# Deep attention: score products of even and odd heads, alternated behind a lead of three head pairs

## What was changed

`scores` handles both halves in one call. It lays the even mask, issues the products of the first three pairs of even heads, waits for bank 7 and lays the odd mask. Then the remaining five pairs of even heads alternate, product by product, with the first five pairs of odd heads, and the last three pairs of odd heads come alone. The even half counts `d_sim` at its last product, within the alternation's end, and the odd half at its own last product. The products themselves, their number and their operands stay the same.

```diff
--- before.py
+++ after.py
@@ -797,6 +797,7 @@
         BEFORE = 8
         AFTER_A = 2
         NG = T // GT
+        LEAD = 3
 
         def wait_from_one(eng, s, value):
 
@@ -1038,27 +1039,43 @@
                     ins = nc.tensor.transpose(banks(0, 2)[:, c * P:(c + 1) * P], D_qk[:, 0, c * P:(c + 1) * P], ident[:, :])
                 ins.then_inc(d_qT_ps, 1)
 
-            def scores(l, n, e):
+            def scores(l, n):
 
                 m = T * l + n
-                if e == 0:
-                    pe.wait_ge(d_kT, m + 1)
-                    pe.wait_ge(d_qT, m + 1)
-                    if n:
-                        pe.wait_ge(d_carry, m)
+                mask = mask_win[:, n % TB:n % TB + 1, :]
+
+                def products(e, pairs):
+                    at = slice(64 * e, 64 * e + 64)
+                    for c in pairs:
+                        for w in range(NQ):
+                            yield nc.tensor.matmul(ps[WIN * w:WIN * w + WIN, 6 + e, 64 * c:64 * c + 64],
+                                                   D_qT[at, c, WIN * w:WIN * w + WIN], D_kT[at, n % 2, c, WIN * w:WIN * w + 2 * WIN],
+                                                   start=False, stop=(c == PAIRS - 1))
+
+                def mask_products(e):
+                    nc.tensor.matmul(ps[:, 6 + e, :], identb[:, :], mask.to_broadcast([P, PAIRS, 2 * WIN]), start=True, stop=False)
+
+                pe.wait_ge(d_kT, m + 1)
+                pe.wait_ge(d_qT, m + 1)
                 if n:
-                    pe.wait_ge(d_pT, 2 * m - 1 + e)
+                    pe.wait_ge(d_carry, m)
+                    pe.wait_ge(d_pT, 2 * m - 1)
                 else:
-                    pe.wait_ge(e_xs if e else e_x2, NG * l + 1)
-                mask = mask_win[:, n % TB:n % TB + 1, :]
-                at = slice(64 * e, 64 * e + 64)
-                nc.tensor.matmul(ps[:, 6 + e, :], identb[:, :], mask.to_broadcast([P, PAIRS, 2 * WIN]), start=True, stop=False)
-                for c in range(PAIRS):
-                    for w in range(NQ):
-                        ins = nc.tensor.matmul(ps[WIN * w:WIN * w + WIN, 6 + e, 64 * c:64 * c + 64],
-                                               D_qT[at, c, WIN * w:WIN * w + WIN], D_kT[at, n % 2, c, WIN * w:WIN * w + 2 * WIN],
-                                               start=False, stop=(c == PAIRS - 1))
-                ins.then_inc(d_sim, 1)
+                    pe.wait_ge(e_x2, NG * l + 1)
+                mask_products(0)
+                for ins in products(0, range(LEAD)):
+                    pass
+                if n:
+                    pe.wait_ge(d_pT, 2 * m)
+                else:
+                    pe.wait_ge(e_xs, NG * l + 1)
+                mask_products(1)
+                for even, odd in zip(products(0, range(LEAD, PAIRS)), products(1, range(PAIRS - LEAD))):
+                    pass
+                even.then_inc(d_sim, 1)
+                for odd in products(1, range(PAIRS - LEAD, PAIRS)):
+                    pass
+                odd.then_inc(d_sim, 1)
 
             def turn_p(l, n, e):
 
@@ -1149,8 +1166,7 @@
             with pe.Fori(0, DEPTH) as l:
                 def step(k):
 
-                    scores(l, k, 0)
-                    scores(l, k, 1)
+                    scores(l, k)
                     project_queries(l, k + 1, 0)
                     if k:
                         values(l, k - 1, (0,))
@@ -1171,8 +1187,7 @@
 
                 for k in range(T - 1):
                     step(k)
-                scores(l, T - 1, 0)
-                scores(l, T - 1, 1)
+                scores(l, T - 1)
                 values(l, T - 2)
                 group_back(l, 0)
                 turn_p(l, T - 1, 0)
```

## The computation

```python
for i in range(DEPTH):                       # 6 layers
    x = attn_layer(shift_tokens(x), Wqkv[i], q_scale[i], k_scale[i], Wo[i]) + x
    x = ffn_layer(shift_tokens(x), ...) + x

# attn_layer: project, normalise q and k per head, rotate, then per head and window
sim = jnp.einsum('bhwie,bhwje->bhwij', bq, bk2) * QK_SCALE
sim = jnp.where(mask, -jnp.finfo(sim.dtype).max, sim)
attn = jax.nn.softmax(sim, -1)
out = jnp.einsum('bhwij,bhwje->bhwie', attn, bv2)
```

## The kernel as it stood

| what | before |
|---|---|
| median of three executions | 4625.67 us |
| the profiled execution: its time, its span | 4631.98 us, 4630.2 us |
| TensorE busy | 4285.4 us, 93% |
| VectorE busy | 3690.3 us, 80% |
| ScalarE busy | 3307.1 us, 71% |
| GpSimd busy | 2155.5 us, 47% |
| TensorE busy from 1920 to 2100 us, per 20 us | 19.91 to 19.96 us |
| start of two successive query powers (L939, GpSimd) | 2008.28 and 2023.38 us |

### Its profile

The page is one execution under the profiler, slowest core; times in us unless marked ns, Lnnn a source line. Parts: engine busy times, 40 slices in busy tenths (PEclk is TensorE's granted clock), DMA queues, the critical chain, the costliest instruction groups (busy, mean ns, idle before and its releaser), DMA issues.

```text
span 4630.2 us, 166550 instructions
## 1 busy us (share of the span) xinstructions
PE 4285.4 (93%) x68635; PEld 2983.8 (64%) x68635; DVE 3690.3 (80%) x6994; ACT 3307.1 (71%) x9579; POOL 2155.5 (47%) x914
## 2 busy tenths in 40 slices
PE   5999997767999999999999999999999999999995
PEld 4888874444666666666566665666666666566663
DVE  5777776567999779897799977989779897698975
ACT  3666653336888668887688876888768887688872
POOL 0000001005666446664476644766447674466642
PEclk9999997998999999999999999999999999999997
DMA  1000000002322213232132321223212322132331
GB/s 58 1 2 1 2 8 12 0 2 59 80 75 76 71 43 79 72 80 71 43 78 73 80 71 43 76 75 77 74 41 75 78 75 76 38 76 71 78 82 49
DMA packets 222940, 257.47 MB, mean 56 GB/s; under 512 B 92550, under 2 KB 121248, under 8 KB 221024
## 3 DMA queue, kind: packets, MB, share of 16 engines
q1 hardware_dynamic: 218016, 244.64, 20.2%
q10 hardware_dynamic: 4160, 2.10, 0.2%
HBM read 27.59 MB, written 4.19 MB: 7 GB/s over the span
## 4 chain that ended last, share of the span: by engine, by line
PE 48%; POOL 14%; DVE 10%; issue 9%; ACT 2%; DMA 0%; POOLq 0%; ACTq 0%; DVEq 0%
PE ps L994 15%; PE ps L1089 6%; PE ps L1058 5%; PE ps L1100 5%; POOL arena L939 4%; POOL arena L934 4%; POOL arena L943 3%; PE ps L1032 3%; PE ps L1128 2%; PE ps L1118 2%; PE ps L1119 2%; PE ps L1068 2%; PE ps L1038 2%; DVE arena L1383 2%; DVE arena L1368 2%
## 5 line engine op out<-in xcount | busy, mean ns | idle before, releaser
L1250 ACT ACTIVATE arena<-ps,arena 128x64 f32<-128x64 f32 x3072 | 1197.4, 419 | 303.0 <-DVE arena L1397 302.9
L994 PE MATMUL ps<-Wqkv,XS 128*128 128x512 f32 x2320 | 1190.3, 624 | 22.3 <-ACT arena L1238 11.4
L947 POOL TENSOR_TENSOR arena<-arena 128x1024 f32<-128x1024 f32 x193 | 454.0, 2352 | 893.5 <-DVE arena L1368 893.5
L1250 ACT ACTIVATION_READ_ACCUMULATOR arena<-ps,arena 128x1 f32 x3072 | 674.6, 220 | 0.0
L939 POOL TENSOR_TENSOR arena<-arena,half 128x16 f32<-128x16 f32 x193 | 564.3, 2924 | 70.8 <-ACT arena L1250 33.8
L1089 PEld LDWEIGHTS ps<-arena 64*64 64x64 f32 x24576 | 399.6, 135 | 297.2 <-issue 296.1
L934 POOL TENSOR_TENSOR arena<-arena,half 128x16 f32<-128x16 f32 x194 | 562.6, 2900 | 29.9 <-DVE arena L1377 29.9
L994 PEld LDWEIGHTS ps<-Wqkv,XS 128*128 128x128 f32 x2320 | 377.6, 193 | 263.9 <-issue 221.8
L1374 DVE TENSOR_REDUCE floored<-arena 128x16 f32<-128x1024 f32 x387 | 469.6, 1213 | 43.8 <-ACT arena L1222 43.7
L943 POOL TENSOR_TENSOR arena<-arena 128x1024 f32<-128x1024 f32 x193 | 453.8, 2351 | 96.9 <-DVE arena L1368 96.9
L1222 ACT ACTIVATE arena<-ps 128x1024 f32<-128x1024 f32 x387 | 408.8, 1056 | 97.8 <-PE ps L994 97.5
(11 more groups left out here) (170 smaller groups left out, 7700.2 us busy)
## 6 DMA issues: line engine op xcount, KB each, us to landing
arena<-arena SPq DMA_DIRECT2D x1158, 128.0 KB
arena<-arena SPq DMA_DIRECT2D x770, 64.0 KB, 2.0
Wqkv<-in_L_ffn_Wqkv SPq DMA_DIRECT2D x7, 1536.0 KB, 6.0
XT<-X SPq DMA_DIRECT2D x48, 128.0 KB
XT<-X SPq DMA_DIRECT2D x48, 127.0 KB
Wo<-in_L_ffn_Wo SPq DMA_DIRECT2D x7, 512.0 KB, 4.0
W<-in_L_ffn_W SPq DMA_DIRECT2D x7, 341.0 KB
X<-in_L_attn_x SPq DMA_DIRECT2D x4, 512.0 KB, 6.1
```

The lines of the kernel that those rows point to most:

```text
L947: nc.gpsimd.tensor_tensor(out=D_qk[:, 0, :], in0=D_t1[:, 0, :], in1=D_t2[:, 0, :], op=ALU.add).then_inc(d_q, 1)
L994: return nc.tensor.matmul(ps[:, 2 * j + c, :], XS[:, t * P:t * P + P], Wqkv[:, at], start=True, stop=True)
L1250: ins = nc.scalar.activation(D_p[:, 64 * at:64 * at + 64], ps[:, 6 + e, 64 * c:64 * c + 64], ACT.Exp, bias=D_bias[:, at:at + 1], scale=D_r ...
```

## Measured

The edit hardly moved the run time (+0.38%).

The changed kernel took 4639.12 us (median of 20 executions, 4628.49 to 4649.14), the kernel before 4619.65 us (median of 20, 4609.57 to 4631.16). The ratio is 1.0038, with a 95% interval of 1.003 to 1.0046: the change made the kernel slower by about 18 us by this ratio (the two medians differ by 19.5 us). The forecast was 4622 us, with a difference of at most 0.2% as the likeliest outcome; the time lies in the range of 4596 to 4680 us, on the slow side of it.

A forecast was written before the change was run, and what follows sets the result against it. Mid-layer steps of 15.10 us were held by waits over GpSimd, VectorE and ScalarE, with the scores off that chain. 186 steps times zero, less some 3 us at the layers' edges, gave 4622 us, range 4596 to 4680 us.

The forecast's parts named there:

- TensorE is not what holds a regular mid-layer step: Mid-layer: the chain of waits runs over GpSimd, VectorE and ScalarE; the step stays 15.10 us, TensorE gains only about 0.6 us idle.
- alternation runs at 7.5 ns per record: Scores on TensorE: 80 alternated records at 7.5 ns, an estimate, half of 14.7, take 0.60 us.
- The terms that the prediction names: Even half's readiness: loads from 2011.02, lead 0.35 us, odd mask with gap 0.41, alternation 0.60; ready near 2012.55, before 2012.84.
- twice as fast: Alternated score records at 7.5 ns instead of 14.7: 0.60 us, even half ready ahead of VectorE's row maximum at 2012.84.
- not faster at all: Strongest counter-case: alternation takes 1.18 us, even half and ScalarE about 0.3 us late; 186 steps give 56 us, 4682 us.
- 186 steps change by nothing: Steps keep 15.10 us because the even half is ready in time: 186 steps times zero.
- a few steps at the layers' edges gain 0.1 us each: Layer edges, where TensorE bounds: perhaps a few steps gain 0.1 us each, some 3 us in all.
- the even bias might meet GpSimd's add: If the even half is late, its bias, at 2013.55, nears the add at 2014.06; the odd bias there took 2.03 us, not 0.17.

## Review

### Why the prediction was wrong

**The main cause.** The change made the even half's count arrive 0.71 us later (3.68 to 4.39 us after the start of GpSimd's query power), and VectorE, which wants it at 4.56 us, is now released at 4.59. With a late count alone, all products in their old order (row maximum at 4.66 us), the kernel took 4638.41 us, 1.0035 times the kernel before; the change made it 1.0038. And where three odd pairs were left out, which removes most of TensorE's stalls (gaps with nothing to wait for that the trace shows), alternation with the late count still cost 0.5% against the old order (0.9971 against 0.9921). That lateness costs time is shown. That it is the larger part of the change's 18 us is not: a second cost, TensorE's stalls behind its faster scores, acts beside it, as the next paragraphs show.

**That TensorE is not what holds a regular mid-layer step** was right. Loads of the scores ended 0.29 us earlier (5.03 to 4.74 us), TensorE was busy 44 us less in all, and the median step stayed at 15.10 us. With 0.35 us of products per tile simply left out, regular steps (tiles 3 to 12, 16 to 25, 29 and 30 of each layer) stayed at 15.10 us too. It was not right of all steps: in that kernel six irregular steps of every layer (tiles 13 to 15 and 26 to 28) fell to 15.10 us, 28 us in all against the profile before, and the whole took 0.9921. These are the steps in which 24 of the 34 stalls of the kernel before lie.

**That alternation runs at 7.5 ns per record** is the step that failed. It was half of the sequential 14.7 ns, and measured were 10.7 ns, so that the alternated stretch took 0.86 us instead of 0.60. By the assumed figure the even half would have been ready 0.3 us before VectorE wanted it. By the measured one it is ready 0.03 us after: not late enough to lengthen a quiet step, but with nothing left to absorb a delay. The terms that the prediction names add up to 2012.38 us, not to the 2012.55 that it gives; the other 0.17 us, the way from the last load to a count that VectorE can act on, it did not name, and 0.20 us was measured for it. The prediction had named both ends, twice as fast and not faster at all (0.3 us late, 4682 us), and put no price on the point between, where the median step is unchanged and the disturbed ones pay.

**That 186 steps change by nothing** failed with it. Of 132 regular steps 44 were longer than 15.12 us, before 7. Above 15.10 us each, these 132 steps add up to 7.4 us, before to 1.2 us. Of the 7.4 us, 1.3 lie in 17 steps whose row maximum alone was late and 6.0 in 23 steps in which TensorE stalled, with or without a late row maximum; before, one regular step had a stall.

**That a few steps at the layers' edges gain 0.1 us each** found no support. There VectorE sits idle until the even half is ready, so the even half's delay counts and not TensorE's total: in all six last tiles the row maximum began 2.17 us after the even mask instead of 1.48. What reaches the step's end is less clear. From the mask to the residual addition the six tiles took 10.80 us in the mean before and 10.92 after, and a stall of 1.0 to 1.9 us in each of them can hide the 0.69 us. The shortest such stretches of all kernels were 9.2 us where the last tile had the old order and count, and 9.9 us where it had the change's. With the late count in the tiles 0, 1 and 31 alone the ratio was 1.0013, interval 0.9995 to 1.003.

**That the even bias might meet GpSimd's add** did not happen: it began 5.31 us after the query power's start (5.27 before), and the add at 5.74 us.

**What the change did besides.** In the value products, which follow the scores, stalls of TensorE rose from 16 to 44, and to 88 with a lead of one pair instead of three, where the whole ratio was 1.0159. Nearly all of TensorE's stalls (32 of 34 before, 63 of 66 in the change, 117 of 118 with one pair of lead) end 1.1 to 1.7 us after a packet of the instruction queue has ended, where 9% would by chance: TensorE, which now goes through the scores faster, more often stands still for its next instructions. With the odd mask cut, so that the even half was in time in mid-layer, the alternated kernel still took 1.0040 and the sequential one 1.0021. This points to a cost of the alternation itself of about 0.2%, but the intervals overlap, and why the sequential one came out above 1 stays open.

**How the 18 us divide** is open. The kernel with the late count alone had 0.07 us more lateness than the change, worth about 10 us, so lateness of the change's own size should cost some 6 us by it (an estimate: 1.0035 of 4620 us is 16 us, less 10). The alternation's own 0.2% would be 9 us. The kernels with fewer odd products, however, put 0.5% on lateness and alternation with hardly a stall, most of it at the layers' edges. Single profiles of one kernel differ too much at the edges (920 to 933 us summed over kernels with and without late counts) to settle it.

### What to carry to other kernels

When a producer's half-way signal is moved to speed up the whole, compare the signal with the moment its consumer is free, and ask for a margin, not for equality: a signal 0.7 us early has room for a hiccup of its producer, and one at zero passes it on (without any stall, row maxima up to 0.15 us late and steps up to 15.22 us long instead of 15.10). Alternating two groups delays the first group's end by the second group's share unless the overlap is perfect, so price it with a measured rate or keep the alternation behind the first group's end. Look at the steps with no cover (a loop's first and last) separately, and over all their repetitions: one pair of last tiles showed a loss of 1.06 us here, the mean of six 0.12 us. And ask what a faster engine runs into next: here it was the supply of its own instructions.

### What the runs showed of the hardware

- Two row halves of 64 rows, products of 32 weight columns and 64 moving columns in f32: 14.7 ns per record alone, 10.7 ns alternated (10.5 ns with seven pairs). The value products, which alternate row halves and load 64 weight columns, stayed at 16 ns.
- TensorE can stand still in the middle of a run of identical products with no releaser, up to 1.9 us. Faster product streams brought more such gaps in the value products behind them (16, 44, 88), fewer instructions brought fewer (8). The gaps are tied to the instruction packets: 32 of 34 before, 63 of 66 in the change and 117 of 118 with one pair of lead ended 1.1 to 1.7 us after a packet of the queue "q8 instruction" had ended, and 9% of all moments lie so far behind one. What fills the 1.1 to 1.7 us no run shows.
- The page "Runtime: NRT & Kernel Launch" of the Trainium skill, section "Instruction fetch mechanics", says that instructions come in blocks of 16 KiB and that crossing a block's end is mostly hidden. The trace agrees on the size: 546 packets carried 8.95 MB, 16.4 KB each. How much is hidden differs by kernel here: TensorE's stalls came to 7 us with 12 of the 64 score products of a tile left out, to 28 us before, to 36 us in the change and to 76 us with one pair of lead.
- A VectorE operation of 0.17 us on SBUF operands that begins during GpSimd's addition of 1024 columns takes until that addition ends (1.98 us, from 2013.68 to 2015.66, the addition from 2013.29 to 2015.64). During GpSimd's power on 16 columns the same operation took 0.17 us.
